# Clears in parts, down weights parked by slot, shared weights returned early, and shared blocks reordered in a two-layer attention and expert kernel

### What is the reference?

```python
x = L0_attn_x                                   # (4, 512, 256) f32
xn = _layernorm(x)
x = x + linear_attention(xn)                    # relu(q), relu(k), per head of 32, then w_proj and b_proj
      + moe0(xn)                                # 16 experts of 176 units, top 6, weights from the softmax
xn = _layernorm(x)
# layer 1: a recurrence over the 512 positions, and 8 experts (top 2) with 2 shared ones
u = einsum('bsd,hd->bsh', xn, W_in) + b_in
state = tanh(u_t + state * gamma + beta)        # 512 steps in order, 4 batches x 512 hidden
y = einsum('bsh,dh->bsd', states, W_out) + b_out
moe1 = sum over the top 2 of cw * (silu(x @ wg.T) * (x @ wu.T)) @ wd.T
shared = (silu(x @ sw_gate.T) * (x @ sw_up.T)) @ sw_down.T      # 352 units
return x + y + moe1 + shared
```

### What does the change do?

Five things change. (1) The clear of `xrows0` is issued in 6 parts in pairs 0 to 5 of phase 0 instead of in one during the attention sums; the four clears of `yrows` go one to a block, and the clear of `xrows` in 16 parts instead of 18. (2) The down weights of layer 0 are parked slot by slot, between the loads of phase 0, instead of in 16 stores in phase 1, and their layout in DRAM follows. (3) The parked shared weights come back into the staging buffers at unit 29, the routed ones on ScalarE's queue at unit 32, the down weights at unit 36 on SyncE's. (4) The order of units: shared blocks 0 and 1 directly behind the sorted tiles of layer 0, and shared block 3 at the end, with its banks shared with the last projection; the steps of the recurrence are spread anew. (5) Scatters, gathers and combines go four to a pair or unit, weight pieces up to four a pair, and three tails of shared units go from GpSimd to VectorE.

```diff
-FILL_PARTS = (1, 1 + len(GROUPS), 18)
+FILL_PARTS = (6, 1 + len(GROUPS), 16)
...
-UNITS = (routed_units(0) + shared_units(0) + routed_units(1) + shared_units(1) + shared_units(2)
-         + routed_units(2) + shared_units(3) + routed_units(3))
-UNIT_STEPS = [5] * 32 + [4] * 3 + [3] * 12 + [0] * 2 + [12] * 3 + [11] * 20
+UNITS = (routed_units(0) + shared_units(0) + shared_units(1) + routed_units(1) + shared_units(2)
+         + routed_units(2) + routed_units(3) + shared_units(3))
+UNIT_STEPS = [5] * 32 + [4] * 12 + [0] * 3 + [11] * 6 + [10] * 19
+DVE_TAILS = range(35, 38)
...
-    parked_down0 = nc.dram_tensor("parked_down0", [E0, HF, 2, 2, DIM], f16, kind="Internal").ap()
+    parked_down0 = nc.dram_tensor("parked_down0", [CH0 // 2, E0 * UNITS0, 2, 2, DIM], f16, kind="Internal").ap()
...
-        PAIR_PIECES = {(0, 10): (28, 29, 30), (1, 0): (31, 32, 33), (1, 1): (34, 35, 36), (1, 2): (37, 38, 39),
-                       (1, 3): (40, 41), (1, 5): (42,), ...
-        SCATTER0 = {(0, 6 + k) if k < 5 else (1, k - 5): (3 * k, 3 * k + 3) for k in range(BATCHES0 * K0 // 3)}
+        PAIR_PIECES = {(0, 10): (28, 29, 30), (1, 0): (31, 32, 33, 34), (1, 1): (35, 36, 37, 38), (1, 2): (39, 40, 41),
+                       (1, 5): (42,), ...
+        SCATTER0 = {(0, 7 + k) if k < 4 else (1, k - 4): (4 * k, 4 * k + 4) for k in range(BATCHES0 * K0 // 4)}
...
-        FILLS = {0: {k: (2, k - 2) for k in range(2, PAIRS)}, 1: {k: (2, 9 + k) for k in range(9)}}
+        FILLS = {0: {k: (0, k) if k < 6 else (2, k - 6) for k in range(PAIRS)}, 1: {k: (2, 5 + k) for k in range(PAIRS)}}
...
-            46: [("norm_turn", (6, late)), ("rows", (2, 0))],
-            47: [("logits", (6, late[1])), ("rows", (2, 1)), ("inputs", (2, 0, late)), ...
-            50: [("rank", (2, late[1]))],
-            51: [("attend", (1, late)), ("scatter", (2, 0)), ("scatter", (2, 1))],
+            44: [("norm_turn", (6, late)), ("rows", (2, 0)), ("split_states", (1, 0)), ("split_states", (1, 1))],
+            45: [("logits", (6, late[1])), ("rows", (2, 1)), ("inputs", (2, 0, late)), ("split_states", (1, 2))],
+            48: [("rank", (2, late[1]))],
+            49: [("scatter", (2, 0)), ("scatter", (2, 1))],
...
-        GATHERS = {**{35 + n: (3 * n, 3 * n + 3) for n in range(16)}, ...
-        COMBINES = {u + 1: pieces for u, pieces in GATHERS.items()}
+        GATHERS = {**{35 + n: (4 * n, 4 * n + 4) for n in range(12)}, ...
+        COMBINES = {**{37 + n: (4 * n, 4 * n + 4) for n in range(6)}, **{43 + n: (24 + 3 * n, 27 + 3 * n) for n in range(8)},
...
+            def park_down0(c):
+                half, at = c // (CH0 // 2), c % (CH0 // 2)
+                sp.dma_start(parked_down0[at, :, half, :, :],
+                             W[:, CHUNK0 + c, :, 4 * P:PIECE]).then_inc(down0_parked, 16)
+            for piece in range(EARLY + 2, SLOTS):
+                sp.wait_ge(pieces_split, piece - 1)
+                sp.dma_start(stage[:, piece % 2, :], weights[piece, :, :]).then_inc(stage_loaded[piece % 2], 16)
+                if piece - 2 < REC:
+                    park_down0(piece - 2 - CHUNK0)
+                if piece >= SLOTS - (EARLY - CHUNK0):
+                    park_down0(piece - SLOTS + EARLY - CHUNK0)
...
-            def park_down0():
-                sp.wait_ge(pieces_split, SLOTS)
-                for i in range(UNITS0):
-                    for half in range(2):
-                        first = CHUNK0 + half * CH0 // 2
-                        sp.dma_start(parked_down0[:, i::UNITS0, half, :, :],
-                                     W[i::UNITS0, first:first + CH0 // 2, :, 4 * P:PIECE]).then_inc(down0_parked, 16)
...
+            def bring_back_shared():
+                sp.wait_ge(pieces_split, SHARED_PIECE + 1)
+                sp.wait_ge(parked_shared, 16)
+                sp.dma_start(shared_w.rearrange("p q t n -> p (q t n)"), parked[0][:, E1 * EXPERT:]).then_inc(shared_back, 16)
...
             load_down(DOWN_PIECE)
+            load_down(DOWN_PIECE + 1)
             park_chunks()
-            park_down0()
-            for piece in range(DOWN_PIECE + 1, DOWN_PIECE + 4):
-                load_down(piece)
...
+            load_tiles(0)
+            load_tiles(1)
             load_shared_down()
-            for r in range(2):
-                load_tiles(r)
...
-                                                    start=n == 0, stop=n == 3 * KH - 1,
+                                                    start=n == 0 and not onto, stop=n == 3 * KH - 1,
...
+            def bring_back():
+                act.wait_ge(tile_gated_up, 2 * PAIRS_OF[0])
+                act.wait_ge(parked_out[0], 16)
+                routed = E1 * EXPERT
+                nc.scalar.dma_start(flat[:, 0:routed], parked[0][:, 0:routed]).then_inc(parked_back[0], 16)
...
-                if j == 1:
-                    fill(0, 0)
-                    for part in range(FILL_PARTS[1]):
-                        fill(1, part)
+                fill(1, j)
...
-            attend(BLOCKS - 1, Y[1])
             for i in range(*LATE_GATHERS):
                 combine(i)
+            shared_add(BLOCKS - 1, late)
```

More of the change, by code:

```diff
@@ L236, in build @@
         routed_gu = flat[:, 0:E1 * EXPERT].rearrange("p (e g r) -> p e g r", e=E1, g=2)
-        _, shared_w = sorted_gu(flat)
+        shared_w = stage[:, :, :].rearrange("p a n -> p (a n)").bitcast(f16)[:, 0:SHARED * EXPERT]\
+            .rearrange("p (q t n) -> p q t n", q=2 * KD, t=2)
         routed_down = down_view(flat[:, DOWN_AT:])
@@ L391, in build @@
         SHARED_PIECE = DOWN_PIECE + 2 * len(DOWN_EXPERTS)
-        PAIR_PIECES = {(0, 10): (28, 29, 30), (1, 0): (31, 32, 33), (1, 1): (34, 35, 36), (1, 2): (37, 38, 39),
-                       (1, 3): (40, 41), (1, 5): (42,), (1, 6): (43,), (1, 7): (44,), (1, 8): (45,), (1, 9): (46,),
-                       (1, 10): (47,)}
-        SCATTER0 = {(0, 6 + k) if k < 5 else (1, k - 5): (3 * k, 3 * k + 3) for k in range(BATCHES0 * K0 // 3)}
+        PAIR_PIECES = {(0, 10): (28, 29, 30), (1, 0): (31, 32, 33, 34), (1, 1): (35, 36, 37, 38), (1, 2): (39, 40, 41),
+                       (1, 5): (42,), (1, 6): (43,), (1, 7): (44,), (1, 8): (45,), (1, 9): (46,), (1, 10): (47,)}
+        SCATTER0 = {(0, 7 + k) if k < 4 else (1, k - 4): (4 * k, 4 * k + 4) for k in range(BATCHES0 * K0 // 4)}
         SUM_COPY, SUM_TURN, NORM, NORM_TURN, INPUT_A, INPUT_B = 1, 2, 2, 4, 5, 6
@@ L482, in build @@
             28: [("sum_turn", (3, late))],
+            32: [("bring_back", ())],
             36: [("split_states", (0, 0))],
-            37: [("shared_add", (0, late)), ("split_states", (0, 1))],
+            37: [("shared_add", (0, Y[0])), ("split_states", (0, 1))],
             38: [("split_states", (0, 2))],
             39: [("split_states", (0, 3))],
+            40: [("shared_add", (1, late))],
             41: [("attend", (0, late))],
-            46: [("norm_turn", (6, late)), ("rows", (2, 0))],
@@ L489, in build @@
[L489 to L492, removed]
-            50: [("rank", (2, late[1]))],
-            51: [("attend", (1, late)), ("scatter", (2, 0)), ("scatter", (2, 1))],
-            52: [("shared_add", (1, Y[0])), ("scatter", (2, 2)), ("scatter", (2, 3))],
@@ new lines, in build @@
+            45: [("logits", (6, late[1])), ("rows", (2, 1)), ("inputs", (2, 0, late)), ("split_states", (1, 2))],
+            46: [("inputs", (2, 2, late)), ("exp", (6,)), ("split_states", (1, 3))],
+            47: [("more_inputs", (3,))],
+            48: [("rank", (2, late[1]))],
+            49: [("scatter", (2, 0)), ("scatter", (2, 1))],
+            50: [("attend", (1, late)), ("scatter", (2, 2)), ("scatter", (2, 3))],
+            53: [("norm_turn", (7, late)), ("rows", (3, 0))],
+            54: [("logits", (7, late[1])), ("rows", (3, 1)), ("inputs", (3, 0, late))],
@@ L502, in build @@
+            55: [("shared_add", (2, Y[0])), ("inputs", (3, 2, late)), ("exp", (7,))],
+            57: [("rank", (3, late[1])), ("more_inputs", (4,))],
+            58: [("scatter", (3, 0)), ("scatter", (3, 1))],
+            59: [("scatter", (3, 2)), ("scatter", (3, 3))],
             61: [("split_states", (2, 0)), ("split_states", (2, 1))],
             62: [("split_states", (2, 2)), ("split_states", (2, 3))],
-            66: [("shared_add", (3, late))],
-            67: [("attend", (2, late))],
-        }
@@ L507, in build @@
-        GATHERS = {**{35 + n: (3 * n, 3 * n + 3) for n in range(16)}, **{53 + n: (48 + 3 * n, 51 + 3 * n) for n in range(5)},
-                   58: (63, 64), 65: (64, 67), 66: (67, 70), 67: (70, 72)}
-        COMBINES = {u + 1: pieces for u, pieces in GATHERS.items()}
+            64: [("attend", (2, late))],
+        }
+        GATHERS = {**{35 + n: (4 * n, 4 * n + 4) for n in range(12)}, **{53 + n: (48 + 4 * n, 52 + 4 * n) for n in range(4)},
+                   64: (64, 67), 65: (67, 70), 66: (70, 72)}
@@ L510, in build @@
```

(111 more changed lines are left out.)

### What did one profiled run look like?

The page is one execution under the profiler, slowest core; times in us unless marked ns, Lnnn a source line. Parts: engine busy times, 40 slices in busy tenths (PEclk is TensorE's granted clock), DMA queues, the critical chain, the costliest instruction groups (busy, mean ns, idle before and its releaser), DMA issues.

```text
span 847.0 us, 14068 instructions
## 1 busy us (share of the span) xinstructions
PE 637.1 (75%) x3827; PEld 386.6 (46%) x3829; DVE 495.8 (59%) x1685; ACT 373.7 (44%) x1062; POOL 304.6 (36%) x337
## 2 busy tenths in 40 slices
PE   6719897998696774889999947786683557477863
PEld 3515443544242322556777725564461334245642
DVE  7804888665751663656656623766478356756662
ACT  2406443454352443375556623434533345554460
POOL 4304322664373353423412213753044450204003
PEclk8959999999999796899999987899886776787886
DMA  8390375786698625958979696771021341333113
GB/s 292 115 314 1 126 249 167 270 265 212 205 339 248 204 87 110 192 144 203 233 176 206 168 261 139 174 172 57 31 70 38 95 109 53 88 111 94 45 56 112
DMA packets 146442, 131.98 MB, mean 156 GB/s; under 512 B 72793, under 2 KB 132281, under 8 KB 145849
## 3 DMA queue, kind: packets, MB, share of 16 engines
q1 hardware_dynamic: 101713, 65.28, 29.3%
q0 software_dynamic: 11776, 32.52, 13.9%
q10 hardware_dynamic: 32880, 33.29, 12.2%
HBM read 45.79 MB, written 69.53 MB: 136 GB/s over the span
## 4 chain that ended last, share of the span: by engine, by line
PE 26%; issue 25%; DVE 17%; DMA 10%; ACT 8%; SPq 6%; POOL 6%; ACTq 1%; POOLq 0%; DVEq 0%
PE U L1242 6%; PE Y L1287 5%; DVE zbuf L2096 5%; PE Y L871 4%; SPq L784 4%; DMA stage<-weights 3%; ACT RING L1528 3%; DMA SH<-parked_down 2%; POOL W L2310 2%; PE U L1090 2%; PE G L871 2%; POOL hl L2246 2%; PE U L871 2%; DVE xres L2040 2%; DVE hl L2130 1%
## 5 line engine op out<-in xcount | busy, mean ns | idle before, releaser
L1528 ACT ACTIVATE RING<-zbuf 128x16 f32<-128x16 f32 x512 | 110.6, 216 | 198.5 <-DVE zbuf L2096 190.9
L2096 DVE TENSOR_TENSOR_SCAN zbuf<-gam,RING 128x32 f32<-128x32 f32 x512 | 129.2, 252 | 112.2 <-ACT RING L1528 110.3
L2246 POOL TENSOR_TENSOR hl<-scr,hh 128x512 f16<-128x512 f32 (+2 forms) x56 | 65.6, 1171 | 238.8 <-ACT hh L1504 238.6
L871 PE MATMUL G<-xT,W 128*128 128x512 f16 (+2 forms) x336 | 92.8, 418 | 37.8 <-ACT scr L1493 20.9
L871 PE MATMUL U<-xT,W 128*128 128x512 f16 (+2 forms) x336 | 87.4, 399 | 0.8 <-DVE scr L2112 0.8
L1242 PE MATMUL U<-W 128*128 x384 | 71.9, 326 | 16.5 <-DMA W<-xrows 13.3
L871 PEld LDWEIGHTS G<-xT,W 128*128 128x128 f16 (+3 forms) x336 | 37.6, 117 | 80.1 <-ACT scr L1493 25.6
L871 PE MATMUL Y<-hh,W 128*128 128x512 f16 x176 | 61.3, 389 | 13.0 <-POOL hl L2246 13.0
L2335 POOL DMA_DIRECT2D SH<-parked_down x64 | 34.0, 532 | 101.6 <-issue 101.6
L2112 DVE TENSOR_TENSOR scr<-scr,U 128x512 f32<-128x512 f32 (+2 forms) x56 | 38.1, 680 | 53.7 <-PE U L871 31.7
L1287 PE MATMUL Y<-W,hh 88*128 x224 | 46.3, 317 | 26.6 <-DVE hl L2130 26.6
(11 more groups left out here) (248 smaller groups left out, 1244.3 us busy)
## 6 DMA issues: line engine op xcount, KB each, us to landing
xrows<-zeros ACTq DMA_DIRECT2D x13, 1280.0 KB, 6.0
yrows<-scr SPq DMA_DIRECT2D x60, 256.0 KB
SH<-parked_down POOLq DMA_DIRECT2D x64, 176.0 KB, 3.2
xrows<-zeros ACTq DMA_DIRECT2D x1, 8320.0 KB, 26.3
stage<-weights SPq DMA_DIRECT2D x20, 384.0 KB
xrows<-zeros ACTq DMA_DIRECT2D x5, 1408.0 KB, 7.2
stage<-weights SPq DMA_DIRECT2D x14, 256.0 KB
RING<-weights SPq DMA_DIRECT2D x8, 384.0 KB, 8.2
```

What stands on the lines that cost most here:

```text
L871: last = nc.tensor.matmul(bank_, w(wp), act(ap), start=start and n == 0, stop=stop and n == count - 1)
L1528: nc.scalar.activation(RING[:, (t + 1) % RING_T, ::2], zbuf[:, 1::2], ACT.Tanh).then_inc(state_done, 1)
L2096: nc.vector.tensor_tensor_scan(zbuf[:, :], gam[:, :], RING[:, t % RING_T, :], 0.0, ALU.mult, ALU.add)\
L2246: nc.gpsimd.tensor_tensor(hl[rows, a, :], h32[a][rows, :], hh[rows, a, :], ALU.subtract)\
```

### How long did it take before?

| | before |
|---|---|
| median of the runs | 848.92 us |
| profiled execution's own time | 848.79 us |
| its span | 847.0 us |
| TensorE busy | 637.1 us (75%) |
| VectorE busy | 495.8 us (59%) |
| ScalarE busy | 373.7 us (44%) |
| GpSimd busy | 304.6 us (36%) |
| mean granted TensorE clock | 0.87 |

### Faster or slower?

Run time went down by 6.4%.

The kernel after takes 793.83 us (median of 9 runs, 791.27 to 799.07) against 848.47 us (10 runs): a ratio of 0.9362, 95% interval 0.9338 to 0.9385, so 54 us less. The profiled execution took 795.11 us and its span is 793.5 us. Its TensorE is busy 643.8 us (81%), VectorE 490.7, ScalarE 372.5 and GpSimd 302.6: nearly the same work in a shorter span. The mean granted TensorE clock is 0.893.

A forecast was written before the change was run, and what follows sets the result against it. The prediction took the kernel as bound in turn by different things and summed by stage: -101 us, a few us taken back for shared DMA engines and a full GpSimd, giving about 755 us, range 718 to 805.

The forecast's parts named there:

- The stall at the start: Before phase 0: TensorE's 21.9 us wait for ScalarE's copies nearly goes with the large clear in six parts, -20 us.
- Phase 1 and the first tiles: Phase 1: parking by slot frees a 31 us run of SyncE stores, earlier scatters bring transposed tiles sooner; together -28 us.
- The few us taken back for DMA traffic in phase 0: Phase 0: clears, weight loads and parking share the DMA engines, four scatters a pair fill GpSimd; a few us lost.
- The sorted tiles gain nothing, the wait behind them 8 us: The 64 sorted tiles stay TensorE-bound; behind them shared blocks 0 and 1 fill most of a 9.4 us wait, -8 us.
- Three units fewer before block 2: From 487 to 615 us: three units fewer before block 2's recurrence and four gathers a unit save some 20 of 128 us.
- The tail: Last 256 recurrence steps, 615 to 820 us: 0.73 us a step instead of 0.80, block 2's 15.3 us wait hidden, -18 us.
- The end: Behind the last step: late gathers and combines are done before it, -7 us of 27.
- The other side: Phase 0 turns DMA-bound, half as long again; shared tails on VectorE slow the recurrence; 855 us; slower given 0.04.

### Why was the prediction right in direction and range, and its sum too large?

The forecast was 755 us, in a range of 718 to 805 us; 793.83 us were measured, 54 us less than before instead of 94. The main causes are two, each shown by a kernel with it alone: clearing in parts (-18 us alone; 21 us lost when it alone is undone) and the new order of units with the early return of the shared weights (-24 us alone). Together 42 of the 54 us. Of the other 12, the parking of the down weights by slot accounts for 4 to 7 us, which are lost when it is undone; the rest was not taken apart.

The forecast was a sum of stages, and the two traces give each its measure:

| stage | forecast, us | traces, us |
|---|---|---|
| start, to phase 0 | -20 | -22.8 |
| phase 0 to the first sorted tile | -28, and 7 taken back | -10.9 |
| sorted tiles, to step 208 | -8 | +8.4 |
| step 208 to step 256 | -20 | -16.5 |
| the last 256 steps | -18 | -6.1 |
| behind the last step | -7 | -5.7 |

Three terms were too large: the front by 10 us even with the 7 taken back, the sorted tiles by 16, the last steps by 12. The measured time lay 39 us from the forecast, and within the range because that was 87 us wide.

**The stall at the start: right.** The claim was that TensorE's 21.9 us wait goes once ScalarE no longer stands behind the large clear, for 20 us. Phase 0 starts 22.8 us earlier. ScalarE was held not by the 8,320 KB clear (0.42 us to issue) but by the 128 KB one behind it (20.98 us); in parts, no clear takes over 0.43 us. The Trainium skill says, in Perfetto Trace Analysis, section DMA Instruction — HWDGE (DVE, Sync), that the duration of such an instruction covers the wait for the descriptor generator, which one instruction holds at a time, and not the movement of the data. The trace agrees as far as it goes: the large clear was issued in 0.42 us and landed after 26.3, and the same 128 KB clear took 20.98 us behind the large one and 0.33 us alone. What filled the 20.98 us, a wait for the generator or something else, no run here shows.

**Phase 1 and the first tiles: right mechanism, size 28 us claimed, about 11 seen.** The stores that parked the down weights did hold back weight pieces: with them put back alone, ScalarE's silu kept TensorE waiting 17.3 us instead of 6.1. But the sum added to this the earlier scatters as if they were free. With the scatters, the weight pieces and SyncE's order put back alone, the time was 794.61 us, the same: 16.0 us of waiting for transposed tiles came back, and the 17th chunk of phase 1 started 8.9 us earlier, the first sorted tile 1.0. From the start of phase 0 to the first sorted tile the kernel after gained 10.9 us.

**The few us taken back for DMA traffic in phase 0: about 8, and from another source.** From the start of phase 0 to the third chunk of phase 1 the kernel after lost 8.0 us. With the clears alone moved there that stretch lost 0.9 us (phase 0 took 105.5 us, before 105.2), so the clears are not to blame by themselves. Without the clears but with parking and four pieces a pair it lost 6.0 us; with clears and pieces but the parking late, 7.7; with clears and parking but three pieces and three scatters a pair, 2.6. So the larger part hangs on the pieces and scatters, four a pair. These are differences of single executions.

**The sorted tiles gain nothing, the wait behind them 8 us: too kind.** The wait behind them did shrink: from the last pair of sorted tiles to shared block 0 it took 8.4 us before and 4.0 after, and as much with the order of units alone. But the tiles themselves got slower. From the first to the last pair they took 155.7 us before and 164.1 after. In the kernels that park the down weights by slot, whatever else they change, this was 160.8 to 165.3 us; in those with the 16 stores of before it was 155.4 to 158.4. With the parking put back alone it was 158.4, so most of the loss goes with that parking, which the forecast had as pure gain. In that kernel a lag of 8.3 us at the first sorted tile had shrunk to 0.2 us at the fourth shared unit. Part of it is TensorE's own pace: in the first eight pairs the same 281 matmuls were busy 43.0 us at a granted clock of 0.87, and 40.2 us at 0.93 with the parking put back, which is 2.9 of the 4.3 us between the two. Why, whether by the new layout that the fetches read or by the traffic, was not tried.

**Three units fewer before block 2, 20 us: 16.5, but it was two units.** From step 208 to step 256 it took 127.5 us before and 111.0 after, and 110.3 with the order alone. The new order has three routed units fewer there, but one shared unit more: 15 units instead of 17. At a mean of 7.5 us a unit before and 7.4 after, two units are nearly the whole gain. They were not saved but moved behind step 256, into the stretch that the next term expected to shrink.

**The tail: 18 us forecast, 6 measured.** The forecast took 0.70 us a step from the quiet last stretch and put the 256 steps at 0.73, which is 187 us; they took 0.78, or 198.5 us, after 204.6 before. The recurrence is a chain of one scan on VectorE and one tanh on ScalarE; of its 255 intervals after, 161 were under 0.515 us, so bare. The other 94 took 117 us in sum (95 took 124 us before); in them the two engines do, or wait for, something else that stands between two steps in their order. An estimate from the traces: 256 bare steps at 0.505 us are 129 us; VectorE's busy time besides the scans (norms, routing, combines, tile products) is 60 us before and 63 after. Together they are 189 of 205 us before and 192 of 199 after. So what the chain lost beyond that fell from about 16 to 7 us, in keeping with the 15.3 us wait for block 2's rows that is gone, and 3 us of it came back as VectorE work, since two more units stand in this stretch. The forecast's 187 us lay below bare steps and other work together. That the two simply add is a reading of these sums, not shown by a run. That the steps set the pace was shown by leaving out the last 128 of them: 26 us less.

**The end: right, 5.7 us for 7.** From the last step to the end 27.6 us became 21.9. It is still not only the last projection: GpSimd issues the last gathers behind the tail of the last shared unit, until 784 us, and the last combines follow.

**The other side** (phase 0 bound by DMA and half as long again, tails of shared units on VectorE slowing the recurrence, 855 us) did not come about. Half of phase 0's 105 us is 53 us, and no row gave the other 47 that 855 us needs. The three tails fell between step 208 and step 256, a stretch that got shorter, not longer. Phase 0 took 110.8 us instead of 105.2, with the DMA share at 0.80 instead of 0.62, and TensorE busy 101.4 us of it (stretch, us, busy us and counts of TensorE, its weight loads, VectorE, ScalarE and GpSimd, granted clock, DMA share, GB/s):

```profile
57.30:168.10 110.80, 101.36 (x477) 48.05 (x478) 76.08 (x207) 46.16 (x76) 49.09 (x54) 0.94 0.80 259
```

**Left open.** Which piece of the reordering brings most (two units fewer before block 2, the early return, or gathers four a unit) was not taken apart. Nor was the cause of the slower sorted tiles.

### What carries over to other kernels?

An engine that issues a DMA behind a very large one can stand still for most of the large one's transfer, and everything that waits for its arithmetic stands too; look for a long issue of a small transfer. A serial chain woven into other work is budgeted as its bare steps plus the other work on its engines: the rate of a quiet stretch must not be carried to a busy one, and here moving its start forward was worth more than removing a wait beside it. Gains in series do not add: a stall removed in one stage is worth what is still there at the start of the chain that sets the end, so follow the same instruction through both traces. And work that a new order takes from one stretch turns up in another: count what stands in each before you price it.

### What did the runs show of the hardware?

The sizes are the unexpected part. A clear of 8,320 KB was issued in 0.42 us and landed in 26.3 us, while the next issue on the same queue took 20.98 us; six parts of 1,280 or 1,408 KB in pairs 0 to 5 of phase 0, one every 7 to 12 us, were issued in at most 0.43 us each. Clears in parts alone brought phase 0 from 206 to 239 GB/s, some 3.5 MB more in it (rate times time), and lengthened it by 0.3 us; with parking and the denser pieces and scatters it moved 259 GB/s, some 7 MB more, and was 5.6 us longer.
